# Recurrent layer: norm rows on ScalarE, the cell in units of the cap, and squares summed by TensorE

### What is the reference?

```python
def softcap(x, a=10.0):
    return a * jnp.tanh(x / a)
pre = jnp.einsum('btd,df->btf', layernorm(x), W) + b
i_pre, f_pre, o_pre, z = jnp.split(pre, 4, axis=-1)
i_gate = softcap(i_pre + input_bias)
f_gate = -jax.nn.softplus(f_pre)
def step(carry, inp):
    c, n, m = carry
    m_next = jnp.maximum(f_t + m, i_t)
    i_s = jnp.exp(i_t - m_next)
    f_s = jnp.exp(f_t + m - m_next)
    c = f_s * c + i_s * tanh(z)
    n = f_s * n + i_s
    h = sigmoid(o_pre) * (c / (n + 1e-6))
rms = jnp.sqrt(jnp.mean(jnp.square(h), axis=-1, keepdims=True) + 1e-8)
x = x + h / rms * scale
```

### Which lines change?

Four things change in the recurrent layer:

- The rows of the layer norm are written by ScalarE, as x times the reciprocal deviation plus a shift, instead of VectorE; VectorE computes the shift.
- The gates and the running maximum are kept in units of the cap (divided by 10). The tanh goes straight into the scan, the forget gate's weights are divided by 10 beforehand, its bias comes by a fourth matmul of 33 rows, and exp takes the factor 10 as its scale. GpSimd's product with the cap goes away.
- The transposes of the output back to rows become matmuls with a diagonal of the scale. The last step then multiplies by the reciprocal rms and adds x in one VectorE operation; GpSimd's add goes away. The transposed norm rows have one PSUM buffer instead of two.
- The squares are taken by one ScalarE operation of 512 columns and summed by four TensorE products with a column of ones, instead of four ScalarE operations with accumulation.

```diff
--- before.py
+++ after.py
...
         bias_i = sb("a_bias_i", [P, 1])
         bias_o = sb("a_bias_o", [P, 1])
-        scale_b = sb("a_scale_b", [P, D])
+        scale_col = sb("a_scale_col", [P, 1])
+        diag = sb("a_diag", [P, D])
+        bf_row = sb("a_bf_row", [33, D])
+        bf_r = sb("a_bf_r", [33, D], f32r)
+        bf_w = sb("a_bf_w", [33, D], f32r)
+        ones_f = sb("a_ones_f", [33, 512])
+        ones_r = sb("a_ones_r", [33, 512], f32r)
         one_col = sb("a_one", [P, 1])
...
         lnv = sb("a_lnv", [P, 2, 4])
         rstd = sb("a_rstd", [P, 2, 4])
+        shift = sb("a_shift", [P, 2, 4])
         XN = sb("a_XN", [P, 2, 4, D])
...
         sp = sb("a_sp", [P, 2, 512])
         i_tanh = sb("a_i_tanh", [P, 2, 512])
-        i_neg = sb("a_i_neg", [P, 2, 512])
         z_tanh = sb("a_z_tanh", [P, 2, 512])
...
         oc = sb("a_oc", [P, 512])
         H2 = sb("a_H2", [P, 2, 512])
-        sq = sb("a_sq", [P, D])
-        ss = sb("a_ss", [P, 4])
-        ln_ss = sb("a_ln_ss", [P, 4])
-        r_rms = sb("a_r_rms", [P, 4])
-        Y = sb("a_Y", [P, 2, 4, D])
+        H2sq = sb("a_H2sq", [P, 512])
+        ln_ss = sb("a_ln_ss", [P, 2, 4])
+        r_rms = sb("a_r_rms", [P, 2, 4])
         X1 = sb("a_X1", [P, 2, 4, D])
-        ps_t = ctx.enter_context(nc.psum_tensor("a_ps_t", [P, 2, 512], fp32))
+        ps_t = ctx.enter_context(nc.psum_tensor("a_ps_t", [P, 512], fp32))
+        ps_s = ctx.enter_context(nc.psum_tensor("a_ps_s", [P, 512], fp32))
         ps_g = ctx.enter_context(nc.psum_tensor("a_ps_g", [P, 4, 512], fp32))
...
             sync.dma_start(b_col[:, :], dram["b"].rearrange("(c p) -> p c", p=P), allow_slow_non_contiguous=True).then_inc(s_load, 16)
             sync.dma_start(ib_col[:, :], dram["input_bias"].rearrange("(p a) -> p a", a=1), allow_slow_non_contiguous=True).then_inc(s_load, 16)
-            sync.dma_start(scale_b[:, :], dram["scale"].partition_broadcast(P)).then_inc(s_load, 16)
-
-            sync.wait_ge(s_load, 64)
+            sync.dma_start(scale_col[:, :], dram["scale"].rearrange("(p a) -> p a", a=1), allow_slow_non_contiguous=True).then_inc(s_load, 16)
+            b_f = dram["b"].rearrange("(c o p) -> c o p", p=D, o=1)[GF]
+            sync.wait_ge(s_zero, 1)
+            sync.dma_start(bf_row[0:1, :], b_f).then_inc(s_load, 16)
+            sync.dma_start(bf_row[32:33, :], b_f).then_inc(s_load, 16)
+
+            sync.wait_ge(s_load, 96)
             def step(s):
                 if s.exists(GROUPS):
-                    need_apart(sync, (s_load, 64), (s_xn, s - 3))
+                    need_apart(sync, (s_load, 96), (s_xn, s - 3))
                     sync.dma_start(X[:, s.of(4)], x_t[:, bass.ds((s * 4).value(), 4), :]).then_inc(s_x[s.of(4)], 16)
...
                     g = s - 2
-                    need_apart(sync, (s_load, 64), (s_x1, g - 1))
+                    need_apart(sync, (s_load, 96), (s_x1, g - 1))
                     sync.dma_start(XR[:, g.of(2)], x_t[:, bass.ds((g * 4).value(), 4), :]).then_inc(s_xr[g.of(2)], 16)
                 if (s - 4).exists(GROUPS):
                     g = s - 4
-                    need_apart(sync, (s_load, 64), (s_x1, g + 1))
+                    need_apart(sync, (s_load, 96), (s_x1, g + 1))
                     sync.dma_start(x1_t[:, bass.ds((g * 4).value(), 4), :], X1[:, g.of(2)]).then_inc(s_out[g.of(2)], 16)
...
                     j = g.of(2)
-                    need_apart(pool, (s_prep, 1), (s_it, g + 1), (s_ia, g - 1))
-                    nc.gpsimd.tensor_scalar(i_neg[:, j], i_tanh[:, j], CAP, None, ALU.mult).then_inc(s_in, 1)
-
-                    need(pool, s_m, g + 1)
-                    need(pool, s_fa, g)
+                    need_apart(pool, (s_prep, 1), (s_m, g + 1), (s_fa, g))
                     nc.gpsimd.tensor_tensor(f_sum[:, :].rearrange("p (b t) -> p b t", b=2), M[:, j, :, 0:T],
...
                     nc.gpsimd.tensor_tensor(f_arg[:, :].rearrange("p (b t) -> p b t", b=2), M[:, j, :, 1:T + 1],
                                             f_sum[:, :].rearrange("p (b t) -> p b t", b=2), ALU.subtract).then_inc(s_fa, 1)
-                if (s - 3).exists(GROUPS):
-                    g = s - 3
-                    j = g.of(2)
-                    need(pool, s_y, g + 1)
-                    need(pool, s_xr[j], g.turn(2) * 16 + 16)
-                    need(pool, s_out[j], g.turn(2) * 16)
-                    nc.gpsimd.tensor_tensor(X1[:, j], Y[:, j], XR[:, j], ALU.add).then_inc(s_x1, 1)
-
-            steps(pool, GROUPS, 3, 4, step, 8)
+            steps(pool, GROUPS, 1, 4, step, 8)
         @block.scalar
         def _(act):
-            act.wait_ge(s_load, 64)
-            act.wait_ge(s_prep, 5)
+            act.wait_ge(s_load, 96)
+            act.wait_ge(s_prep, 6)
             nc.scalar.copy(w_hi[:, :], w_f[:, :]).then_inc(s_whi, 1)
...
                     need(act, s_ia, g + 1)
                     need(act, s_cn, 2 * g)
-                    nc.scalar.activation(i_s[:, :], i_arg[:, :], ACT.Exp).then_inc(s_is, 1)
+                    nc.scalar.activation(i_s[:, :], i_arg[:, :], ACT.Exp, scale=CAP).then_inc(s_is, 1)
                     need(act, s_fa, g + 1)
-                    nc.scalar.activation(f_s[:, :], f_arg[:, :], ACT.Exp).then_inc(s_fs, 1)
+                    nc.scalar.activation(f_s[:, :], f_arg[:, :], ACT.Exp, scale=CAP).then_inc(s_fs, 1)
+                g = s - 3
+                if g.exists(GROUPS):
+                    need(act, s_h2, g + 1)
+                    need(act, s_ss, g)
+                    nc.scalar.activation(H2sq[:, :], H2[:, g.of(2)], ACT.Square).then_inc(s_sq, 1)
                 g = s - 1
                 if g.exists(GROUPS):
                     need(act, s_g, 4 * g + 1 + GI)
-                    need(act, s_in, g - 1)
+                    need(act, s_ia, g - 1)
                     nc.scalar.activation(i_tanh[:, g.of(2)], ps_g[:, GI], ACT.Tanh, bias=bias_i[:, :], scale=-1.0 / CAP).then_inc(s_it, 1)
...
                     need(act, s_rstd, g - 1)
                     nc.scalar.activation(lnv[:, g.of(2)], mv[:, g.of(2), :, 1], ACT.Ln, bias=eps_ln[:, :]).then_inc(s_lnv, 1)
+                g = s - 3
+                if g.exists(GROUPS):
+                    need(act, s_ss, g + 1)
+                    nc.scalar.activation(ln_ss[:, g.of(2)], ps_s[:, 0:4], ACT.Ln, bias=eps_rms[:, :], scale=1.0 / D).then_inc(s_lnss, 1)
                 g = s - 1
...
                     need(act, s_cut, g + 1)
                     need(act, s_fln, g)
-                    nc.scalar.activation(f_exp[:, :], f_cut[:, :], ACT.Exp).then_inc(s_fexp, 1)
+                    nc.scalar.activation(f_exp[:, :], f_cut[:, :], ACT.Exp, scale=CAP).then_inc(s_fexp, 1)
                 g = s - 0
...
                     need(act, s_xn, g - 1)
                     nc.scalar.activation(rstd[:, g.of(2)], lnv[:, g.of(2)], ACT.Exp, scale=-0.5).then_inc(s_rstd, 1)
+                g = s - 3
+                if g.exists(GROUPS):
+                    need(act, s_lnss, g + 1)
+                    need(act, s_x1, g - 1)
+                    nc.scalar.activation(r_rms[:, g.of(2)], ln_ss[:, g.of(2)], ACT.Exp, scale=-0.5).then_inc(s_rms, 1)
                 g = s - 1
...
                     need(act, s_sp, g)
                     nc.scalar.activation(f_ln[:, :], f_exp[:, :], ACT.Ln, bias=one_col[:, :]).then_inc(s_fln, 1)
+                g = s - 0
+                if g.exists(GROUPS):
+                    need(act, s_sh, g + 1)
+                    need(act, s_xt, g - 1)
+                    for t in range(4):
+                        last = nc.scalar.activation(XN[:, g.of(2), t, :], X[:, g.of(4), t, :], ACT.Identity,
+                                                    bias=shift[:, g.of(2), t:t + 1], scale=rstd[:, g.of(2), t:t + 1])
+                    last.then_inc(s_xn, 1)
                 g = s - 2
...
                     need(act, s_xt, g + 1)
                     need(act, s_g, 4 * (g - 1))
-                    nc.scalar.copy(xt_hi[:, g.of(2)], ps_t[:, g.of(2)]).then_inc(s_xhi, 1)
-                g = s - 3
-                if g.exists(GROUPS):
-
-                    need(act, s_ht, g + 1)
-                    need(act, s_lnss, g)
-                    for t in range(4):
-                        need(act, s_ss, 4 * g + t)
-                        nc.scalar.activation(sq[:, :], ps_h[:, g.of(2), t * P:(t + 1) * P], ACT.Square,
-                                             accum_out=ss[:, t:t + 1]).then_inc(s_ss, 1)
-                    need(act, s_ss, 4 * g + 4)
-                    nc.scalar.activation(ln_ss[:, :], ss[:, :], ACT.Ln, bias=eps_rms[:, :], scale=1.0 / D).then_inc(s_lnss, 1)
-                    need(act, s_lnss, g + 1)
-                    need(act, s_y, g)
-                    nc.scalar.activation(r_rms[:, :], ln_ss[:, :], ACT.Exp, scale=-0.5).then_inc(s_rms, 1)
+                    nc.scalar.copy(xt_hi[:, g.of(2)], ps_t[:, :]).then_inc(s_xhi, 1)
...
         @block.vector
         def _(dve):
```

(79 more changed lines are left out.)

### What did one profiled run look like?

How to read it: one execution, slowest core, us unless ns; L and a number is a source line. 1 busy time by engine, 2 the same in 40 slices (tenths; PEclk the granted TensorE clock), 3 DMA queues, 4 the chain that set the end, 5 groups by cost and what they waited for, 6 DMA issues and landing times. The chain is left out here.

```text
span 1287.8 us, 26510 instructions
## 1 busy us (share of the span) xinstructions
PE 923.8 (72%) x7093; PEld 727.5 (56%) x7093; DVE 922.8 (72%) x2628; ACT 732.7 (57%) x1819; POOL 669.5 (52%) x844
## 2 busy tenths in 40 slices
PE   2554544035899889898988898897249999999700
PEld 1333333034676667676766666664149999899600
DVE  3899999425667776878777777885836666666478
ACT  3888888202566555565656565555235566566445
POOL 1444444620334355665757574766725555555534
PEclk9767676557999999999999999998569999999955
DMA  2022211123433454444534433421422222222098
GB/s 67 16 58 65 59 56 50 53 67 94 109 105 94 101 131 116 115 115 124 133 95 107 120 104 90 130 68 34 113 64 70 73 71 64 72 72 73 21 284 239
DMA packets 145650, 118.95 MB, mean 92 GB/s; under 512 B 18672, under 2 KB 134132, under 8 KB 145536
## 3 DMA queue, kind: packets, MB, share of 16 engines
q1 hardware_dynamic: 128448, 96.50, 29.0%
q0 software_dynamic: 8640, 16.93, 4.1%
q10 hardware_dynamic: 8448, 4.20, 1.1%
HBM read 64.86 MB, written 52.58 MB: 91 GB/s over the span
## 5 line engine op out<-in xcount | busy, mean ns | idle before, releaser
L955 DVE TENSOR_REDUCE b_m_neg<-b_ps_m 128x2 f32<-128x512 f32 (+1 forms) x384 | 255.0, 685 | 125.6 <-PE b_ps_m L1208 84.8
L787 POOL TENSOR_SCALAR_AFFINE_SELECT b_PT<-b_PT 128x256 f32<-128x256 f32 (+1 forms) x384 | 177.6, 485 | 193.3 <-ACT b_PT L847 190.6
L847 ACT ACTIVATE b_PT<-b_ps_s 128x512 f32<-128x512 f32 x384 | 215.8, 597 | 66.9 <-PE b_ps_s L1195 38.5
L1473 POOL DMA_INDIRECT results<-e_Y,e_X x142 | 150.4, 1059 | 129.9 <-DVE e_Y L1536 104.7
L804 POOL DMA_INDIRECT slots<-c_pay,b_pos x128 | 127.5, 996 | 33.6 <-issue 29.3
L1581 PE MATMUL e_ps_d<-e_h,e_w 128*128 128x256 f32 x568 | 134.9, 380 | 0.0
L1215 PE MATMUL b_ps_m<-c_QK 128*128 128x256 f32 x512 | 119.4, 322 | 0.0
L1500 ACT ACTIVATE e_h<-e_ps,e_w 128x256 f32<-128x256 f32 x284 | 111.6, 478 | 2.9 <-PE e_ps L1572 1.1
L1195 PE MATMUL b_ps_s<-c_QK 128*128 128x512 f32 x256 | 108.5, 424 | 1.9 <-ACT b_PT L847 1.8
L1581 PEld LDWEIGHTS e_ps_d<-e_h,e_w 128*128 128x128 f32 x568 | 102.9, 191 | 11.1
L1515 DVE CAST e_w<-c_w1s 128x1024 fp32r x71 | 50.7, 714 | 77.6 <-PE e_ps L1572 60.8
(11 more groups left out here) (222 smaller groups left out, 2526.5 us busy)
## 6 DMA issues: line engine op xcount, KB each, us to landing
c_QK<-qk_scr SPq DMA_DIRECT2D x128, 192.0 KB
qk_scr<-b_qk_hi SPq DMA_DIRECT2D x64, 256.0 KB
e_X<-slots SPq DMA_DIRECT2D x71, 130.0 KB, 2.4
qk_scr<-b_qk_lo SPq DMA_DIRECT2D x32, 256.0 KB
f_G<-results SPq DMA_DIRECT2D x32, 256.0 KB, 5.0
a_X<-in_L_attn_x_dram SPq DMA_DIRECT2D x16, 256.0 KB, 3.4
a_XR<-in_L_attn_x_dram SPq DMA_DIRECT2D x16, 256.0 KB, 2.9
x<-a_X SPq DMA_DIRECT2D x16, 256.0 KB, 3.0
```

Source lines behind the costliest of these rows:

```text
L787: nc.gpsimd.affine_select(out=tri, in_=tri, compare_op=ALU.is_ge, fill=0.0, base=0, pattern=[[0, tri.shape[1]], [1, P]], channel_multiplie ...
L847: nc.scalar.activation(PT[:, g % 2, u], ps_s[:, (3 * g + u) % 2], ACT.Exp, scale=HD ** -0.5).then_inc(s_e, 1)
L955: nc.vector.tensor_reduce(out, scores, AX.X, ALU.max, negate=True).then_inc(s_red, 1)
L1473: nc.gpsimd.indirect_dma_start(dram["results"][:, :], bass.IndirectOffsetOnAxis(X[:, j.of(NB_X), u, D:D + 1].bitcast(u32), 0), Y[:, n, u, ...
```

### How fast was the old version?

| what | value |
|---|---|
| median of 3 runs | 1291.47 us (1291.37 to 1296.8) |
| the profiled execution | 1289.55 us, its span 1287.8 us |
| mean granted TensorE clock | 0.861 of full speed |
| busy in the span | TensorE 923.8, VectorE 922.8, ScalarE 732.7, GpSimd 669.5 us |

### What did the forecast say?

A loop through TensorE and ScalarE was to bound the recurrent step: 6.7 + 3.15 + 1.6 + 2.0 + 0.6 = 14.05 us, taken as 13.75. That is +0.6 us in 13 steps, about +8: 1299.5 us, range 1286 to 1308.

### Faster or slower?

New time over old: 1.0138, so slower.

The changed kernel takes 1315.36 us (median of 10 runs, 1310.39 to 1317.74), the kernel before 1296.82 us (median of 10 in the same comparison, 1291.37 to 1303.4). The ratio is 1.0138, with a 95% interval of 1.0113 to 1.0163: about 18 us slower. The profiled execution has a span of 1309.6 us beside 1287.8 us.

A forecast was written before the change was run, and what follows sets the result against it.

The forecast's parts named there:

- VectorE would be relieved and no longer set the step: Recurrent stage: VectorE, busy 29.49 of 30 us, loses the four norm rows (1.12 us a step), leaving it near 12.1 us.
- The loop: Recurrent step: chain through TensorE's gate matmuls and ScalarE back to the cast to xt_hi, 14.05 us, taken as 13.75.
- the bias matmul: TensorE, start of xt_lo to z_tanh: the forget gate's bias matmul lengthens 6.26 us to about 6.7.
- The allowance of 0.3 us for steps at the higher clock: Recurrent step: TensorE gets the higher clock in a part of the steps, so 13.75 us is taken instead of 14.05.
- From the last tanh to f_ln: Recurrent step, z_tanh to f_ln: 2.85 us become about 3.15 with the logarithm and exponential of the squares.
- The norm rows on ScalarE: ScalarE behind f_ln, ahead of n_ln: four norm rows hold it about 1.6 us, at 478 ns each.
- The baseline and the count: Recurrent stage: 13.75 us against one read step of 13.13 us, +0.6 us in 13 steps, about +8.
- The squares were called harmless: ScalarE: squares shrink from 1.6 to 0.6 us, but stand where it waited for GpSimd and TensorE anyway.
- Preparation and drain: Before and after the recurrent steps: preparation costs about 2 us more, the drain gives about 2 back.
- The way to a faster kernel: TensorE at its higher clock for most of the stage: step falls to VectorE's 12.5 us, about 1284 us; faster 0.19.

### Why was the prediction wrong: right loop, bias matmul priced at less than half, and the baseline misread?

It forecast 1299.5 us, 0.6% slower, from 1286 to 1308; the measured median is 1315.36 us beside 1296.82, a ratio of 1.0138. The direction held, the size did not: about 8 us were forecast and about 18 came. Another 5.3 us of the distance to the measured time are no step of the argument: the forecast was added to 1291.47 us, the median of three earlier runs of the kernel before, which measured 1296.82 in the comparison.

- **Main cause of the slowdown.** The forget gate's bias matmul, of 33 rows and 512 columns, stood between the first and the second gate's matmuls, on the path from the split rows (xt_lo) to the last tanh, and that path closes the step's loop. It cost 1.02 us a step there at 1.2 GHz: 1.87 us from the start of the matmul before it to that of the second matmul behind it, where two distances of 0.43 us would be. The whole step grew by 1.34 us. With this one matmul issued earlier, in a gap in which TensorE waits for xt_lo, and all work kept, the mean step fell from 14.25 to 13.23 us and the recurrent layer ended 15.9 us earlier, of the 20.2 us that it had grown. The ratio to the kernel before fell from 1.0138 (1.0113 to 1.0163) to 1.0030 (0.9992 to 1.0067). At the same low clock the step fell from 14.42 to 13.40 us.
- **VectorE would be relieved and no longer set the step: right.** Its busy time fell from 29.49 to 24.71 us in a window of 30, and the layer still got slower. But VectorE alone had not set the step before: with only the norm rows moved in the kernel before, it was busy for 135.26 instead of 147.52 of 150 us, and the step stayed (12.96 beside 12.905 us).
- **The loop was named rightly:** xt_lo, the gate matmuls, the last tanh, the table load, the small logarithms and exponentials, f_ln (the logarithm of the forget gate), the norm rows, the logarithm and exponential of the normaliser, the cast to xt_hi, xt_lo. A usual step of the changed kernel at 1.2 GHz is 7.29 + 3.06 + 3.45 + 0.62 = 14.42 us along it, where 14.05 had been forecast at the low clock; the longest, with a wait for the sums of squares, are 14.8.
- **The term that was mis-sized most: the bias matmul.** The forecast let it lengthen the stretch from xt_lo to the last tanh from 6.26 to about 6.7 us, that is by the 0.43 us by which a matmul of 512 columns follows the one before at 1.2 GHz. The stretch measured 7.29 at that clock, 0.59 more, and 1.02 us are the bias matmul's: neither its weight load nor that of the next ran under the matmul before it. The allowance of 0.3 us for steps at the higher clock was near: the mean stretch was 7.04 us, 0.25 less than at 1.2 GHz.
- **A rule beside it.** The Trainium skill, in "TensorE: Matmul & The Clock Gate", section "Why this matters for your kernels", has a single matmul of 32 rows take the same time as one of 128. By the instruction's own length this case's matmul of 33 rows agrees (0.79 us, as the first matmul of a gate chain has), but its price amid matmuls of 128 rows does not follow from that: there it cost 1.02 us, where one of 128 rows costs 0.43, and the measurement decides.
- **From the last tanh to f_ln: the mean as forecast, in part by luck.** 3.15 us were forecast, and the mean is 3.14. But ten of fourteen steps have 3.06, and three have 3.48 to 3.52 through a wait that was not foreseen: about 0.3 us until the sums of squares are there, which stand behind eight matmuls with the diagonal that take 1.91 us in these steps. With the bias matmul early and these products kept, the step was 13.23 us; with the bias matmul left out and plain transposes in their place it was 13.29, so they are no main cause.
- **The norm rows on ScalarE: sized rightly, 1.64 us forecast as 1.6.** Alone in the kernel before they changed nothing that could be measured (step 12.96 beside 12.905 us, ratio 0.9983 with an interval from 0.9943 to 1.0022). Before, the stretch from f_ln to xt_lo took 4.05 us and was held by VectorE; with the rows on ScalarE it took 4.12 there and 4.08 in the changed kernel (4.2 had been forecast). Taken back in the changed kernel, they gave 0.58 us a step, 0.37 of it in that stretch. The Trainium skill, in "ScalarE: Activation LUTs", section "What ACT_TABLE_LOAD costs", has a column operand for scale or bias add about 93 ns each to 186 ns + 0.833 ns per element; an estimate from these figures for two operands and 128 elements is 479 ns, and the trace has 480 in the mean of 64.
- **The baseline and the count were wrong.** The forecast set 13.75 us against one step of 13.13 us and took 13 steps. The mean step before was 12.905 us, and there are 15 between the first and the last f_ln. With its own 13.75 us, the right baseline and the right count it would have been (13.75 - 12.905) x 15 = 12.7 us and not 8. The remaining 0.5 us a step is the mis-sized TensorE stretch: 0.59 us too little at 1.2 GHz, with 0.1 us given back by the rest.
- **The second bound was not seen.** The squares were called harmless because they stand where ScalarE waits. But the square of H now stands ahead of the table load for the tanh, and H is ready only late. With norm rows, bias matmul and diagonal all undone, the step was 13.13 us, still 0.23 longer than before, and the table load came 1.19 us behind the start of f_s (the forget gate's exponential) instead of 0.65; the last tanh did not wait for TensorE in thirteen of fourteen steps. With only the bias matmul moved the load came 1.93 us behind in about half the steps, 0.64 of that in the wait for H, and 1.2 in the others. So this loop, through GpSimd, H, the square and the small functions of the sums (0.21 us between the last tanh and f_ln), holds the step near 13.1 to 13.3 us. That the square is what lengthens it is read from these timelines and not shown by a run of its own: with the four old squares put back alone (step 13.69) the bias matmul was still there and the last tanh still waited for TensorE, so that this loop could not show.
- **Preparation and drain: both too large.** 2 us each were forecast; the first f_ln came 0.9 us later, and the drain behind the last f_ln was 0.9 us shorter. The products with the diagonal stand in it too: with plain transposes and no bias matmul the drain took 19.8 us instead of 21.5.
- **The way to a faster kernel** that was named, TensorE mostly at its higher clock, did not come: from 60 to 210 us the granted clock was 0.67 of full speed before and 0.65 after.

### What carries over to other kernels?

When a change relieves the full engine, add up the loop that remains, with each piece in the order in which it stands on its engine; work that depends on nothing, such as a bias matmul, belongs in a gap ahead of the dependent chain, and its place was worth 15.9 us of the profiled layer here. Price an added matmul by the starts around it, from the matmul before it to the second one behind it, and look at whether the weight loads on both sides stay hidden. Take the mean of all steps as the baseline, not the one step that was read. Compare steps of two kernels at the same granted clock.

### What did the runs show of the hardware that was not expected?

- A matmul of 33 rows amid matmuls of 128 rows: its weights were loaded with its own start and not under the matmul before, sixteen times of sixteen, and so were the next matmul's. The whole insertion cost 1.02 us at 1.2 GHz, beside 0.43 us a matmul in the row; issued in a gap ahead of the chain it cost nothing that the step shows. Whether the number of rows does this, or something else in that matmul, was not tried.
- An fp32 product of 128 columns, or even of one column, runs as two matmul instructions with a weight load each: four products with one column took 0.95 to 1.71 us, nearly as much as four with 128 columns (1.05 to 2.08 us).
- VectorE's product H, with two inputs in SBUF, took 0.69 us alone and 1.40 to 1.57 us where GpSimd's f_arg ran beside it for 0.85 to 1.02 us; f_arg itself took between 1.18 and 1.75 us.
- The granted clock over the same 150 us of the layer lay between 0.65 and 0.75 of full speed, by the kernel; two kernels with very even steps (13.65 us) had 0.70 and 0.75.
